# The second convolution of a tokenizer from three products instead of four weight blocks

**Profiler page.** One profiled execution on the slowest core, in us unless ns is written; L12 is line 12 of the kernel. 1 busy time (PEld: TensorE's weight loads), 2 busy tenths in 40 slices (PEclk: granted clock), 3 DMA queues, 4 the chain that ended last, 5 costly groups with the idle time before them and its releaser, 6 DMA issues. The chain is left out here.

```text
span 3692.9 us, 43820 instructions
## 1 busy us (share of the span) xinstructions
PE 3048.5 (83%) x13746; PEld 2369.7 (64%) x13746; DVE 2641.2 (72%) x5178; ACT 1963.7 (53%) x5584; POOL 2579.4 (70%) x2156
## 2 busy tenths in 40 slices
PE   5999999988637888874999999999999999997000
PEld 4777777766525665652777777777777777776000
DVE  6899999986636655552557777777778777777367
ACT  4767778766314545552555555555555555554012
POOL 4667777775267766775777777777777777776584
PEclk9999999999757888886999999999999999999555
DMA  2000000010031211102122323223223222321733
GB/s 98 18 15 29 20 23 29 29 29 27 31 109 36 42 40 32 33 20 56 59 65 52 87 82 87 70 84 87 82 61 95 75 82 61 85 84 39 149 108 77
DMA packets 176062, 220.36 MB, mean 60 GB/s; under 512 B 112467, under 2 KB 142610, under 8 KB 167922
## 3 DMA queue, kind: packets, MB, share of 16 engines
q10 hardware_dynamic: 23184, 121.65, 9.3%
q1 hardware_dynamic: 99106, 76.64, 7.5%
q0 software_dynamic: 53568, 19.73, 4.5%
HBM read 128.40 MB, written 71.06 MB: 54 GB/s over the span
## 5 line engine op out<-in xcount | busy, mean ns | idle before, releaser
L1541 POOL DMA_INDIRECT gathered<-scratch_node_src,gather_index x1280 | 1253.8, 980 | 405.1 <-issue 389.8
L1603 PE MATMUL rows_ps<-table_plane,window_hot 128*128 128x512 f32 x6144 | 1484.2, 400 | 29.6 <-ACT quarter_rows L1708 22.3
L1603 PEld LDWEIGHTS rows_ps<-table_plane,window_hot 128*128 128x128 f32 x6144 | 1151.0, 189 | 357.7 <-issue 61.8
L387 PE MATMUL conv_out<-conv_in,w_conv 128*128 128x512 f32 x3600 | 886.8, 409 | 88.8 <-DVE conv_in L192 51.0
L387 PEld LDWEIGHTS conv_out<-conv_in,w_conv 128*128 128x128 f32 x3600 | 694.0, 193 | 280.9 <-issue 86.9
L1655 ACT ACTIVATE near_squared<-source_rows,window_rows 128x256 f32<-128x256 f32 x768 | 348.5, 502 | 457.0 <-PE rows_ps L1603 456.6
L1789 DVE TENSOR_SCALAR window_hot<-source_rows,window_rows 128x256 fp32r<-128x256 f32 x768 | 250.9, 368 | 299.7 <-PE rows_ps L1603 298.1
L224 DVE TENSOR_TENSOR keys<-keys 128x1024 f32<-128x1024 f32 x232 | 417.8, 1841 | 40.4 <-DMA keys<-keys 37.4
L1804 DVE COPY_PREDICATED rows_ps<-window_bits,rows_ps 128x512 f32<-128x512 int32 (+1 forms) x768 | 427.6, 557 | 17.9 <-PE rows_ps L1603 4.7
L549 POOL TENSOR_TENSOR stat<-stat,minus_half 128x8 f32<-128x8 f32 x64 | 134.8, 2107 | 273.5 <-ACT stat L473 273.5
L1658 ACT ACTIVATE window_hot<-near_squared,one_column 128x512 fp32r<-128x512 f32 x384 | 277.6, 723 | 12.5
(11 more groups left out here) (333 smaller groups left out, 4248.0 us busy)
## 6 DMA issues: line engine op xcount, KB each, us to landing
source_rows<-scratch_src_rows ACTq DMA_DIRECT2D x32, 1536.0 KB, 7.5
scratch_edge_state<-state ACTq DMA_DIRECT2D x32, 768.0 KB
gathered<-scratch_node_src,gather_index POOLq DMA_INDIRECT x1280
scratch_expert_out<-expert_out ACTq DMA_DIRECT2D x16, 1024.0 KB
ring<-gathered SPq DMA_DIRECT2D x32, 400.0 KB, 3.0
x_raw<-in_x_dram ACTq DMA_DIRECT2D x16, 768.0 KB, 4.0
scratch_res<-normed ACTq DMA_DIRECT2D x16, 512.0 KB, 2.6
res_group<-scratch_res SPq DMA_DIRECT2D x16, 512.0 KB
```

The source lines that it names most:

```text
L387: m = nc.tensor.matmul(out[:, bank, :].rearrange("p (b j) -> p b j", j=J), wt(a), src[par][:, b, :, dd, kh:kh + J], start=(i == 0 and q == ...
L1541: pool.indirect_dma_start(stage[par][:, f, :], None, d["node_src"], off(ap=idx[par][:, f:f + 1], axis=0))\
L1603: m = mm(gps[b % 2][:, t, :], pick_hot[b % 2][:, k, 128 * t:128 * t + 128], planes[plane][:, k, :, :].rearrange("p h c -> p (h c)"), start ...
```

**Starting point.**

| | before |
|---|---|
| median of three executions | 3702.98 us |
| profiled execution | 3694.92 us |
| its span | 3692.9 us |
| PE busy | 3048.5 us (83%) |
| DVE busy | 2641.2 us (72%) |
| ACT busy | 1963.7 us (53%) |
| POOL busy | 2579.4 us (70%) |
| convolution matmuls, L387 | x3600, busy 886.8 us |

**Reference program.**

```python
B, T, J, LAT = (128, 128, 64, 64)
h = layernorm(x.reshape(b, t, j * 3), ln0_g, ln0_b).reshape(b, t, j, 3)
h = jax.nn.relu(conv2d(h, conv1_w, conv1_b, ((2, 2), (1, 1))))
h = layernorm(h.reshape(b, t, j * 3), ln0_g, ln0_b).reshape(b, t, j, 3)
h = jax.nn.relu(conv2d(h, conv2_w, conv2_b, ((2, 2), (0, 0))))      # kernel 5 x 2: 3 columns in, 2 out
h = layernorm(h.reshape(b, t, j * 2), ln1_g, ln1_b).reshape(b, t, j, 2)
h = jax.nn.relu(conv2d(h, conv3_w, conv3_b, ((2, 2), (0, 0))))
```

**Change tried.** The same outputs are written with a shared product: m = (w0 + w1) x1, o0 = w0 (x0 - x1) + m, o1 = w1 (x2 - x1) + m. Per group there are 3 x 5 x 3 = 45 matmuls in place of 60, on a third PSUM bank. VectorE forms the differences in place ahead of the split of layer 1, ScalarE copies the middle product out of PSUM, VectorE adds it to the two outer products (the addition stands half way between two splits, two passes behind the first layer's), and ScalarE then takes the sums from SBUF in place of PSUM. The summed weights are formed once at the start.

```diff
+            def differences(g):
+
+                x = r[1][:, :, :].rearrange("p b (d j) -> p b d j", j=J)
+                nc.vector.tensor_tensor(x[:, :, 0:3:2, :], x[:, :, 0:3:2, :], x[:, :, 1:2, :].broadcast_to([128, GB, 2, J]), ALU.subtract).then_inc(S("differences"), 1)
+                dve.wait_ge(S("differences"), g + 1)
+
+            def add_products(g):
+
+                dve.wait_ge(S("middle_out"), g + 1)
+                after(dve, S("y2_ready"), g)
+                to = r[2][:, :, :].rearrange("p b (d j) -> p d b j", j=J)
+                outer = c2[:, 0:3:2, :].rearrange("p d (b j) -> p d b j", j=J)
+                both = middle[:, :].rearrange("p (b j) -> p b j", j=J).unsqueeze(1).broadcast_to([128, 2, GB, J])
+                nc.vector.tensor_tensor(to, outer, both, ALU.add).then_inc(S("conv2_added"), 1)
...
+                if k == 1:
+                    differences(g)
                 nc.vector.tensor_copy(upper, whole).then_inc(S(f"upper{k}"), 1)
...
             splits = [(k, s + 1 - k) for s in range(FIRST, END) for k in range(3) if 0 <= s + 1 - k < G]
+            products_behind = {splits.index((0, s + 1)) if s + 1 < G else splits.index((2, s - 2)): s - 1 for s in range(1, G + 1)}
...
                 if rest == 0 and at < len(splits) - 1:
                     split_layer(*splits[at])
+                if rest == PASSES_A_SPLIT // 2 and at in products_behind:
+                    add_products(products_behind[at])
...
+                if k == 1:
+                    half_w = KH * 128
+                    both = r[2][:, :, :].rearrange("p b c -> p (b c)")[:, 0:half_w]
+                    nc.vector.tensor_tensor(both, raw[:, 0:half_w], raw[:, half_w:2 * half_w], ALU.add).then_inc(S("taps_added"), 1)
...
-                after(pe, S(f"sum{k + 1}"), g)
+                after(pe, S("conv2_added" if k == 1 else f"sum{k + 1}"), g)
...
-            taps1 = [(o, [(o + kw, kh, (lambda a, kh=kh, kw=kw: w2[:, a, kh, kw, :])) for kw in range(2) for kh in range(KH)]) for o in range(2)]
+            taps1 = [(o, [(o, kh, (lambda a, kh=kh, o=o: w2[:, a, (0, 2, 1)[o], kh, :])) for kh in range(KH)]) for o in range(3)]
...
-                    act.wait_ge(S(f"conv{k - 1}_done"), g + 1)
+                    act.wait_ge(S("conv2_added" if k == 2 else f"conv{k - 1}_done"), g + 1)
...
+                    elif k == 2:
+                        o = act.activation(r[2][:, b, :], r[2][:, b, :], ACT.Relu, bias=cb[:, 1:2], accum_out=stat[2][:, 0, b:b + 1])
...
+            def middle_product(k, g, par):
+
+                act.wait_ge(S("conv1_done"), g + 1)
+                after(act, S("conv2_added"), g)
+                act.activation(middle[:, :], c2[:, 1, :], ACT.Copy).then_inc(S("middle_out"), 1)
...
-                         (sums, 1, 1), (mean, 1, 1), (squares, 1, 1), (variance, 1, 1), (sums, 2, 2), (mean, 2, 2), (squares, 2, 2), (variance, 2, 2),
+                         (sums, 1, 1), (mean, 1, 1), (squares, 1, 1), (variance, 1, 1), (middle_product, 2, 2), (sums, 2, 2), (mean, 2, 2), (squares, 2, 2), (variance, 2, 2),
                          (normalise, 1, 1), (normalise, 2, 2), (sums, 3, 3))
```

More of the change, by code:

```diff
@@ L117, in tokenizer_and_sort @@
         w1 = n.sb("w_conv1", [128, 2, KH, 3, 128], F32R)
-        w2 = n.sb("w_conv2", [128, 2, KH, 2, 128], F32R)
+        w2 = n.sb("w_conv2", [128, 2, 3, KH, 128], F32R)
         w3 = n.sb("w_conv3", [128, 2, KH, 2, 2, 128], F32R)
         cb = n.sb("conv_bias", [128, 4])
+        middle = n.sb("middle_product", [128, GB * J])
         g0 = n.sb("ln0_gain", [128, D * J])
@@ L151, in tokenizer_and_sort @@
         c1 = n.ps("conv1_out", [128, D, GB * J])
-        c2 = n.ps("conv2_out", [128, 2, GB * J])
+        c2 = n.ps("conv2_out", [128, 3, GB * J])
         c3 = n.ps("conv3_out", [128, 2, GB * J])
@@ L160, in tokenizer_and_sort @@
         ZEROED = 1 + 2
-        flat = [w1[...].rearrange("p i a b c -> p i (a b c)"), w2[...].rearrange("p i a b c -> p i (a b c)"),
+        flat = [w1[...].rearrange("p i a b c -> p i (a b c)"), w2[:, :, 0:2].rearrange("p i a b c -> p i (a b c)"),
                 w3[...].rearrange("p i a b c e -> p i (a b c e)")]
@@ L251, in _ @@
                 dve.wait_ge(S("w_upper"), k + 1)
+                if k == 1:
+                    half_w = KH * 128
+                    both = r[2][:, :, :].rearrange("p b c -> p (b c)")[:, 0:half_w]
+                    nc.vector.tensor_tensor(both, raw[:, 0:half_w], raw[:, half_w:2 * half_w], ALU.add).then_inc(S("taps_added"), 1)
+                    dve.wait_ge(S("taps_added"), 1)
+                    upper, rest = (w2[:, i, 2].rearrange("p b c -> p (b c)") for i in range(2))
+                    nc.vector.tensor_copy(upper, both).then_inc(S("taps_upper"), 1)
+                    dve.wait_ge(S("taps_upper"), 1)
+                    nc.vector.tensor_tensor(rest, both, upper.bitcast(F32), ALU.subtract).then_inc(S("taps_split"), 1)
                 nc.vector.tensor_tensor(w[:, 1, :], raw, w[:, 0, :].bitcast(F32), ALU.subtract).then_inc(S("w_split"), 1)
@@ L284, in _ @@
                     stage(level, j)
-            for k, g in splits[passes[0] // PASSES_A_SPLIT + 1:-1]:
-                split_layer(k, g)
+            done = passes[0] // PASSES_A_SPLIT
+            if passes[0] % PASSES_A_SPLIT < PASSES_A_SPLIT // 2 and done in products_behind:
+                add_products(products_behind[done])
+            for at in range(done + 1, len(splits) - 1):
+                split_layer(*splits[at])
+                if at in products_behind:
+                    add_products(products_behind[at])
             dve.wait_ge(S("sort"), count[0])
@@ L381, in conv @@
                     pe.wait_ge(S("w_split"), PIECES[k])
+                    if k == 1:
+                        pe.wait_ge(S("taps_split"), 1)
                 pe.wait_ge(S(f"y{k}_ready"), g + 1)
-                after(pe, S(f"sum{k + 1}"), g)
+                after(pe, S("conv2_added" if k == 1 else f"sum{k + 1}"), g)
                 for bank, cols in taps:
@@ L452, in sums @@
                         o = act.activation(dump_x[:, b, :], xraw[par][:, b, :], ACT.Identity, scale=-1.0 / widths[0], accum_out=stat[0][:, 1, b:b + 1])
[L453 to L457, removed]
+                    elif k == 1:
+                        o = act.activation(r[1][:, b, :].rearrange("p (d j) -> p d j", j=J), c1[:, :, b * J:(b + 1) * J],
+                                           ACT.Relu, bias=cb[:, 0:1], accum_out=stat[1][:, 0, b:b + 1])
+                    elif k == 2:
+                        o = act.activation(r[2][:, b, :], r[2][:, b, :], ACT.Relu, bias=cb[:, 1:2], accum_out=stat[2][:, 0, b:b + 1])
                     else:
@@ L2230 @@
     arrays["conv1_w"] = tok("conv1_w").transpose(1, 2, 3, 0)
-    arrays["conv2_w"] = tok("conv2_w").transpose(1, 2, 3, 0)
+    arrays["conv2_w"] = tok("conv2_w").transpose(1, 3, 2, 0)
     arrays["conv3_w"] = tok("conv3_w").reshape(2, T, T, KH, 2).transpose(2, 3, 4, 0, 1)
```

**Forecast.** VectorE, in fixed program order, was taken to set the tokenizer's pace at about 56 us for each of 16 groups. About 10 us a group, 11 groups counted fully, gave +110 us, less a little at the end: 3808 us, range 3745 to 3865.

**Effect.** Slower: a run takes 3.5% more time than it did.

The changed kernel takes 3829.44 us (median of four executions, 3828.89 to 3830.82) against 3701.05 us before, timed beside it: the ratio is 1.0348, with a 95% interval of 1.033 to 1.0366. It is 128 us slower. The profiled execution has a span of 3827.2 us, against 3692.9 us.

The account below looks back on a forecast made before the run.

Parts of the forecast that it names:

- the new wait: Tokenizer, first layer's split: the 18.2 us chain starts behind the addition; VectorE idles some 13 us, arriving 5 us later.
- TensorE's saving: Tokenizer convolutions: 15 of 225 matmuls a group removed, 3.6 us each group, 57 us in all, off the path or nearly.
- VectorE's own work: Tokenizer, VectorE: differences and addition, 1,024 elements a row, each near 1.18 us, together 2.4 us a group.
- the stretching: Split and passes behind it: the second convolution output's gain and shift now fall there, stretching VectorE by about 4 us.
- What the wait gives back: Sort passes before the first layer's split: less GpSimd work falls on them; four operations took 14.60 there, against 4.7 undisturbed.
- +9 us a group, +10 with the differences: VectorE in the tokenizer: +5 later at the split, +4 stretching, +1.2 differences, about 10 us a group.
- the count of groups: Tokenizer's 16 groups: 11 count fully for the loss of about 10 us a group.
- The sum of 110 us: Whole tokenizer: about 10 us a group over 11 groups counted fully, +110 us.
- slack in the first and last ones: First and last tokenizer groups: VectorE has slack there, so only 11 groups count fully.
- The 5 us taken off for TensorE being late at the end: End of the tokenizer: a little comes off the +110 us because TensorE is late there.
- The strongest rival: Tokenizer: TensorE sets the pace, transposes and exchanges fill the wait, two thirds of 57 us return: 3665 us; faster: 0.08.

Follow-up runs that it names:

- the kernel where the order was freed: Changed kernel, arithmetic kept, with ScalarE's normalising and GpSimd's gain and shift of the first layer moved ahead of work waiting for the addition: 3724.59 us, ratio 1.0066.

**Why the prediction was right.**

The forecast was 3808 us, 105 us over the 3702.98 us that it started from; measured were 3829.44 us, 128 us over the 3701.05 us timed beside it. Its mechanism held. What it had too small was the number of groups in which the new wait costs time.

- **The main cause: a new wait, made by an order.** It was forecast that the sums of the second convolution, once they stand behind VectorE's addition, hold up the normalising, gain and shift of the first convolution's output, and that VectorE would stand idle for about 13 us a group at the split which needs them. The trace of the changed kernel shows 208.7 us of this wait over 16 groups, 13.0 us each, where the kernel before had 32.9 us. With the wait alone put into the kernel before (a copy of one element a row where the addition would stand) the kernel took 3790.9 us, 90.2 us more than before. With all of the change kept and the first layer's normalising, gain and shift moved ahead of what waits for the addition, it took 3724.59 us, 104.9 us less than the changed kernel. The same move in the kernel before gave 6.7 us. So 90 to 98 of the 128 us (98 is 104.9 less 6.7) are this wait, net of what it gives back.
- **TensorE's saving is off the path.** Forecast: 57 us of matmuls saved, worth nothing or nearly. With the 15 matmuls a group put back by computing the middle product twice, the changed kernel took 3825.95 us, which can't be told from its time without them. Both engines had looked full before (VectorE over 99% busy, TensorE at 97% to 100%); but VectorE waited for nobody in these stretches, and fewer matmuls can't speed up an engine that does not wait for them.
- **The cost of VectorE's own work and of the stretching.** The addition was forecast at 1.18 us and took 1.22 us. The differences, an operation of the same size, were forecast at about 1.2 us and took 3.25 us on average. They start right behind the shift they wait for, just when GpSimd begins the gain of the next layer: in one group GpSimd's gain ran from 587.23 to 589.62 us, and the differences from 587.30 to 590.70 us, 1.08 us past the gain's end. In the kernel where the order was freed they took 1.22 us every time. The forecast had this stretching in a term of its own: about 4 us a group, because the later gain and shift of the second convolution's output would fall on the split and the passes behind it. At the split, with the 1.22 us and 0.96 us that these operations took where the order was freed, the differences were stretched by 32.5 us and the casts by 30.7 us, together about 4 us a group; about 0.9 us a group of stretching was there before. Against the kernel before with the same order, the change without its wait cost 30.6 us, where the two operations are busy for 19.5 us each over the 16 groups.
- **What the wait gives back.** It was forecast that fewer sort operations are stretched while VectorE stands idle, and this is large: the same 452 operations took 522 us in place of 633 us, 7.0 us less a group. The forecast set idle time, relief and the later gain and shift together at +9 us a group, +10 with the differences.
- **The term that was off: the count of groups.** The sum of 110 us counted 10 us for 11 of 16 groups, on the step that VectorE has slack in the first and last ones. Such slack was there in only three groups: there VectorE had waited for the same shift before (12.0, 9.3 and 11.6 us), and in the other 13 the wait is new. The sort ended 134.1 us later, which is 10.3 us for each of the 13 if the three cost nothing. The 5 us taken off for TensorE being late at the end did not show: the sort ended 134.1 us later and the whole execution 134.3 us.

The strongest rival was that TensorE sets the pace and two thirds of the 57 us come back. It fell: the changed kernel is slower, and 240 more matmuls cost it nothing. With the order freed the kernel was still 24 us over before. Whether the saved matmuls are worth anything in that kernel is not shown.

**What to carry to other kernels.**

When a change puts an engine in the middle of a handover that it took no part in, look in the program order of the engine on either side for work that stands behind the new wait and needs none of it: here the change's price fell from 128 us to 24 us over before by two altered lists, with all its arithmetic kept. When two engines both look full, 99% and 100% busy here, ask which of them never waits for the other: fewer matmuls on TensorE brought nothing here, as VectorE did not wait for them. And when idle time appears on an engine whose operations another engine stretches, compare the busy time of the same operations: part of the idle time is paid back there, 111 of 176 us here.

**What the runs showed of the hardware.**

**An operation with one input in PSUM was not held up by GpSimd, one with both in SBUF was.** The differences and the addition are both VectorE operations of 1,024 elements a row with two tensor inputs. The differences read both from SBUF. In the changed kernel they started beside GpSimd's gain in 15 of 16 groups and took 3.35 to 3.41 us there. The addition reads one from PSUM and one from SBUF. In the kernel with the order freed it started beside GpSimd's gain or shift in 11 of 16 groups and took 1.21 to 1.23 us there. One of them (timeline of that kernel):

```profile
581.99 3.52 POOL L605 TENSOR_TENSOR relu<-relu,ln_gain 128x1536 f32<-128x1536 f32 x1 [3.73 <-ACT relu L532]
582.43 1.22 DVE L197 TENSOR_TENSOR relu<-conv_out,middle_product 128x1024 f32<-128x1024 f32 x1 [1.83 <-ACT middle_product L505]
583.57 9.87 DVE L245 TENSOR_TENSOR keys<-keys 128x1024 f32<-128x1024 f32 x4
```

It took 1.22 us and GpSimd's gain 3.52 us, each about its time alone (in the changed kernel the addition took 1.22 us with no gain or shift beside it, and the gain 3.50 us beside an idle VectorE). The sort operations behind it, with both inputs in SBUF, took 9.87 us for four, against 4.75 us for four where nothing stretched them. No run moves an operand of one and the same operation, so the place of the operand as the cause rests on comparing these operations, and on the page below.

The Trainium skill, SBUF — State Buffer, section "Who interferes with whom", states that a VectorE instruction with two SBUF inputs contends with a GpSimd instruction that reads SBUF, and that a VectorE instruction with at most one SBUF input, outside the two-port modes, does not contend. The same page of the Trainium skill, section "Summary: rules for kernel authors", adds that of two that contend the second to issue blocks until the first finishes. The traces agree for gain and shift: 1.22 us with one input in SBUF, 3.40 us with two for differences that began 0.07 us behind the gain, of which 1.08 us lie past the gain's end. They do not agree for GpSimd's power of 8 elements a row: with the order freed it ran from 475.56 to 478.19 us in one group, and the differences beside it, begun 0.38 us behind it, took 1.22 us all the same.

**TensorE's clock was lower where it had new gaps, and no cost of it is seen.** In the windows 420 to 520 and 620 to 720 us the granted clock (a mean over the window, of a full speed of 1) is 0.93 and 0.95, against 0.97 and 1.00 before. TensorE still had 241.1 us of idle time ahead of its convolutions, and VectorE's addition, which needs their result, never waited (0.0 us over 16).
